# The first layer norm of a two-layer graph kernel folded into a centred weight and a degree scale

**Profile.** One profiled execution on the slowest core, in us unless ns is written; L12 is line 12 of the kernel. 1 busy time (PEld: TensorE's weight loads), 2 busy tenths in 40 slices (PEclk: granted clock), 3 DMA queues, 4 the chain that ended last, 5 costly groups with the idle time before them and its releaser, 6 DMA issues.

```text
span 457.3 us, 9843 instructions
## 1 busy us (share of the span) xinstructions
PE 425.9 (93%) x3220; PEld 404.8 (89%) x3220; DVE 415.6 (91%) x1072; ACT 327.1 (72%) x709; POOL 380.6 (83%) x719
## 2 busy tenths in 40 slices
PE   2689999999999999999999999999999999999742
PEld 2678999999999999999999999999999999999741
DVE  1878999999999999999999999999999999999741
ACT  3456667777787777777787778777787778776542
POOL 4547789999989899999989899999989999986533
PEclk9899999999999999999999999999999999999965
DMA  7711111222221122222221122222221121000002
GB/s 219 206 44 32 29 40 47 70 70 70 72 69 38 33 69 69 69 69 69 69 51 41 47 69 69 69 69 69 69 48 36 57 70 47 26 23 25 23 24 69
DMA packets 45465, 28.04 MB, mean 61 GB/s; under 512 B 19072, under 2 KB 44800, under 8 KB 45440
## 3 DMA queue, kind: packets, MB, share of 16 engines
q1 hardware_dynamic: 45440, 27.73, 21.8%
HBM read 19.33 MB, written 8.39 MB: 61 GB/s over the span
## 4 chain that ended last, share of the span: by engine, by line
PE 90%; DVE 4%; DMA 2%; SPq 1%; POOL 1%; ACT 1%; issue 1%; ACTq 0%; POOLq 0%
PE ps L637 82%; PE ps L729 3%; PE ps L736 3%; DMA x<-in_L_gnn_beta_dram 2%; PE ps L721 1%; DVE y L497 1%; DVE bn_y L512 0%; DVE vlo L526 0%; DVE xdlo L594 0%; PE ps L662 0%; POOL rs_o L335 0%; DVE th L453 0%; POOL res L328 0%; DVE out_t L453 0%; DVE Hb L548 0%
## 5 line engine op out<-in xcount | busy, mean ns | idle before, releaser
L320 POOL TENSOR_TENSOR hwlo<-hw,hwhi 128x512 fp32r<-128x512 f32 x32 | 45.3, 1417 | 10.9 <-ACT hwhi L374 10.9
L328 POOL TENSOR_TENSOR res<-x,th 128x512 f32<-128x512 f32 x32 | 41.5, 1298 | 8.4 <-ACT th L382 8.4
L440 ACT ACTIVATE x<-y,nb_y,rs_y 128x256 f32<-128x256 f32 x64 | 35.0, 594 | 18.0 <-POOL nb_y L298 17.9
L594 DVE SCALAR_TENSOR_TENSOR xdlo<-x,sc,xdhi 128x256 fp32r<-128x256 f32 x64 | 44.0, 728 | 2.0 <-ACT xdhi L369 2.0
L324 POOL TENSOR_TENSOR xlo<-x_t,xhi 128x512 fp32r<-128x512 f32 x32 | 44.1, 1379 | 0.0
L386 ACT ACTIVATE v<-z 128x512 f32<-128x512 f32 x32 | 20.3, 633 | 31.0 <-DVE z L602 31.0
L637 PE MATMUL ps<-Ghi,vhi 128*128 128x256 f32 x256 | 40.7, 281 | 1.4 <-DVE vlo L526 1.3
L637 PE MATMUL ps<-W1hi,uhi 128*128 128x512 f32 x128 | 40.2, 395 | 0.9 <-DVE ulo L566 0.9
L637 PE MATMUL ps<-Ghi,vlo 128*128 128x256 f32 x256 | 40.8, 282 | 0.0
L637 PE MATMUL ps<-Glo,vhi 128*128 128x256 f32 x256 | 40.8, 282 | 0.0
L637 PE MATMUL ps<-W1lo,uhi 128*128 128x512 f32 x128 | 40.3, 397 | 0.0
(11 more groups left out here) (120 smaller groups left out, 1577.6 us busy)
## 6 DMA issues: line engine op xcount, KB each, us to landing
adj_t<-in_adj_dram SPq DMA_DIRECT2D x32, 256.0 KB, 3.6
x_t<-in_x_dram SPq DMA_DIRECT2D x32, 256.0 KB, 3.0
out_dram<-out_t SPq DMA_DIRECT2D x32, 256.0 KB, 3.0
wd_t<-in_adj_dram SPq DMA_DIRECT2D x64, 1.0 KB, 2.0
z<-in_L_gnn_W_dram SPq DMA_DIRECT2D x2, 512.0 KB, 5.7
b_b<-in_L_gnn_b_dram SPq DMA_DIRECT2D x2, 256.0 KB, 5.3
x<-in_L_gnn_gamma_dram SPq DMA_DIRECT2D x1, 256.0 KB, 5.9
x<-in_L_gnn_beta_dram SPq DMA_DIRECT2D x1, 256.0 KB, 6.9
```

The lines of the kernel that those rows point to most:

```text
L320: nc.gpsimd.tensor_tensor(hwlo[:, j2], hw[:, j2], hwhi[:, j2].bitcast(F32), ALU.subtract).then_inc(g_w, 1)
L328: nc.gpsimd.tensor_tensor(res[:, j2], x1[:, j], th[:, j2], ALU.add).then_inc(g_res, 1)
L440: last = nc.scalar.activation(x1[:, j, c], y[:, j2, c], ACT.Identity, bias=nb_y[:, j2, c:c + 1], scale=rs_y[:, j2, c:c + 1])
L594: last = nc.vector.scalar_tensor_tensor(xdlo[:, j2, c], x1[:, j, c], sc[:, j, 2 + c:3 + c], xdhi[:, j2, c].bitcast(F32), ALU.mult, ALU.sub ...
```

**Timings so far.**

- median of 3 runs: 457.49 us (456.07 to 458.85)
- profiled execution, span: 457.3 us
- TensorE busy: 425.9 us (93%)
- VectorE busy: 415.6 us (91%)
- GpSimd busy: 380.6 us (83%)
- ScalarE busy: 327.1 us (72%)
- share of TensorE in the chain that ended last: 90%

**Task.**

```python
def _layernorm(x, axis=-1, eps=1e-05):
    m = jnp.mean(x, axis=axis, keepdims=True)
    v = jnp.var(x, axis=axis, keepdims=True)
    return (x - m) / jnp.sqrt(v + eps)

# layer 0, H = (adj != 0)
h = jax.nn.relu(hypergraph_conv(x, adj, W1, b1))
h = layer_norm(h, gamma, beta)
y = hypergraph_conv(h, adj, W2, b2)      # Dn * (H Be H^T (h W2^T)) + b2
x = _layernorm(x + (y + x))
# layer 1, norm = dinv * max(A, I) * dinv
h = jnp.einsum('bnf,fo->bno', x, W)
agg = jnp.einsum('bnm,bmo->bno', norm, h)
x = _layernorm(x + jnp.tanh(agg + b))
```

**Modification.** The first norm is never written. With a mean taken out of each column of W (Wc = W - column mean over its rows), a constant in a row of the input of the second layer's product drops out, so that the mean of y needs no subtraction there; rstd is multiplied onto the degree scale in two columns (rd_y). The residual of the second layer is y*rstd + tanh, in which a row lacks its mean, which the last norm takes out. y is kept at half scale: xb = x + b2/2, b1 and the mask of Dn are halved, and eps is a quarter in both norms' statistics. The xb pass goes from VectorE to GpSimd, the residual from GpSimd to VectorE. y has four buffers, x1 is gone. Before the slots a two-matmul mean of W, its subtraction and the halving of two biases are added.

```diff
@@ gpsimd
-                    nc.gpsimd.tensor_tensor(ve_y[:, j2], ag_y[:, j2, :, 1], eps[:], ALU.add).then_inc(g_ey, 1)
-                    nc.gpsimd.tensor_tensor(nm_y[:, j2], ag_y[:, j2, :, 0], minus[:], ALU.mult)
+                    nc.gpsimd.tensor_tensor(ve_y[:, j2], ag_y[:, j2, :, 1], eps4[:], ALU.add).then_inc(g_ey, 1)
                     pool.wait_ge(g_ey, g + 1)
-                    nc.gpsimd.tensor_tensor(rs_y[:, j2], ve_y[:, j2], half_pow[:, 2:4], ALU.pow).then_inc(g_ry, 1)
+                    nc.gpsimd.tensor_tensor(rs_y[:, j], ve_y[:, j2], half_pow[:, 2:4], ALU.pow).then_inc(g_ry, 1)
                     pool.wait_ge(g_ry, g + 1)
-                    nc.gpsimd.tensor_tensor(nb_y[:, j2], nm_y[:, j2], rs_y[:, j2], ALU.mult).then_inc(g_nby, 1)
+                    nc.gpsimd.tensor_tensor(rd_y[:, j2], sc[:, j, 2:4], rs_y[:, j], ALU.mult).then_inc(g_rdy, 1)
...
-                if live(t, -2):
-                    g, j, j2 = t - 2, (k + 2) % 4, k % 2
-                    pool.wait_ge(a_th, g + 1)
-                    nc.gpsimd.tensor_tensor(res[:, j2], x1[:, j], th[:, j2], ALU.add).then_inc(g_res, 1)
+                once(t, 0, wait_halved)
+                if live(t, 0):
+                    g, j, j2 = t, k, k % 2
+                    if live(g, -2):
+                        pool.wait_ge(v_y, g - 1)
+                    nc.gpsimd.tensor_tensor(xb[:, j2], x_t[:, j], b2_b[:], ALU.add).then_inc(g_xb, 1)
@@ scalar
-                    act.wait_ge(a_x1, g + 1)
-                    for c in range(CT):
-                        last = nc.scalar.activation(xdhi[:, j2, c], x1[:, j, c], ACT.Copy, scale=sc[:, j, 2 + c:3 + c])
+                    act.wait_ge(g_rdy, g + 1)
+                    for c in range(CT):
+                        last = nc.scalar.activation(xdhi[:, j2, c], y[:, j, c], ACT.Copy, scale=rd_y[:, j2, c:c + 1])
...
-                if live(t, 0):
-                    g, j, j2 = t, k, k % 2
-                    act.wait_ge(g_nby, g + 1)
-                    for c in range(CT):
-                        last = nc.scalar.activation(x1[:, j, c], y[:, j2, c], ACT.Identity, bias=nb_y[:, j2, c:c + 1],
-                                                    scale=rs_y[:, j2, c:c + 1])
-                    last.then_inc(a_x1, 1)
@@ vector
+            def centre_w():
+                dve.wait_ge(p_wm, 1)
+                for f in range(DT):
+                    last = nc.vector.tensor_tensor(Wc[:, f], Wn[:, f], ps[:, M_BANK, 0:D], ALU.subtract)
+                last.then_inc(v_wc, 1)
...
-                if live(t, 0):
-                    g, j, j2 = t, k, k % 2
-                    nc.vector.scalar_tensor_tensor(xb[:, j2], x_t[:, j], 2.0, b2_b[:], ALU.mult, ALU.add).then_inc(v_xb, 1)
...
-                        last = nc.vector.scalar_tensor_tensor(xdlo[:, j2, c], x1[:, j, c], sc[:, j, 2 + c:3 + c],
+                        last = nc.vector.scalar_tensor_tensor(xdlo[:, j2, c], y[:, j, c], rd_y[:, j2, c:c + 1],
                                                               xdhi[:, j2, c].bitcast(F32), ALU.mult, ALU.subtract)
...
                     nc.vector.tensor_tensor(Slo[:, j], ps[:, S_BANK[0]:S_BANK[0] + 2, 0:C], Shi[:, j].bitcast(F32),
                                             ALU.subtract).then_inc(v_s, 1)
+                once(t, -1, centre_w)
+                if live(t, -2):
+                    g, j, j2 = t - 2, (k + 2) % 4, k % 2
+                    dve.wait_ge(a_th, g + 1)
+                    for c in range(CT):
+                        last = nc.vector.scalar_tensor_tensor(res[:, j2, c], y[:, j, c], rs_y[:, j, c:c + 1],
+                                                              th[:, j2, c], ALU.mult, ALU.add)
+                    last.then_inc(v_res, 1)
                 if live(t, 1):
                     g, j, j2 = t + 1, (k + 1) % 4, (k + 1) % 2
                     dve.wait_ge(p_r0, g + 1)
@@ tensor
+                pe.wait_ge(s_wb, 4 * 16)
+                for f in range(DT):
+                    last = nc.tensor.matmul(ps[:, M_BANK, 0:D], f_mean[:], Wn[:, f], start=(f == 0), stop=(f == DT - 1))
+                last.then_inc(p_wm, 1)
```

More of the change, by code:

```diff
@@ L90, in bass_resnorm_graph_layers @@
         eps = sb("eps", [P, CT])
+        eps4 = sb("eps4", [P, CT])
+        f_mean = sb("f_mean", [P, P])
         minus = sb("minus", [P, CT])
@@ L102, in bass_resnorm_graph_layers @@
         b2_b = sb("b2_b", [P, CT, D])
+        Wc = sb("Wc", [P, DT, D])
         bL_b = sb("bL_b", [P, D])
@@ L134, in bass_resnorm_graph_layers @@
         xb = sb("xb", [P, 2, CT, D])
[L135 to L138, removed]
+        y = sb("y", [P, 4, CT, D])
+        bn_y, ag_y, rs_y = sb("bn_y", [P, 2, CT, 6]), sb("ag_y", [P, 2, CT, 2]), sb("rs_y", [P, 4, CT])
+        ve_y, rd_y = sb("ve_y", [P, 2, CT]), sb("rd_y", [P, 2, CT])
         xdhi, xdlo = sb("xdhi", [P, 2, CT, D], F32R), sb("xdlo", [P, 2, CT, D], F32R)
@@ L149, in bass_resnorm_graph_layers @@
         Gn, Bn = (buf[:].rearrange("p b t d -> p b (t d)") for buf in (th, out_t))
-        gamma_b, beta_b = (x1[:, q].rearrange("p t d -> p (t d)") for q in range(2))
+        gamma_b, beta_b = (y[:, q].rearrange("p t d -> p (t d)") for q in range(2))
         b_sq = res[:, 0].rearrange("p t d -> p (t d)")[:, 0:2 * P].rearrange("p (o m) -> p o m", m=P)
@@ L156, in bass_resnorm_graph_layers @@
         Y_BANK, A_BANK, W_BANK, HT_BANK = 5, 4, 7, 1
-        G_BANK, B_BANK = (4, 5), 6
+        G_BANK, B_BANK, M_BANK = (4, 5), 6, 7
         psHT = ps[:, HT_BANK, 0:C].bitcast(BF16)
@@ L181, in bass_resnorm_graph_layers @@
             sem(n) for n in ("relu_done0", "relu_done1", "v_hi0", "v_hi1", "hw_hi"))
-        a_xd, a_z, a_th, a_x1, a_o = (
-            sem(n) for n in ("xd_hi", "z_hi", "tanh_done", "x1_ready", "out_ready"))
+        a_xd, a_z, a_th, a_o = (
+            sem(n) for n in ("xd_hi", "z_hi", "tanh_done", "out_ready"))
         v_h, v_sc, v_s, v_at, v_u = (
@@ L192, in bass_resnorm_graph_layers @@
             sem(n) for n in ("o_stats", "hw_biased", "y_summed", "xd_lo", "z_lo"))
-        v_a, v_xb = (
-            sem(n) for n in ("agg_biased", "xb_ready"))
+        v_a, v_res, v_bh, v_wc = (
+            sem(n) for n in ("agg_biased", "residual", "biases_halved", "w_centred"))
+        p_wm = sem("w_mean_in_psum")
         g_ev, g_ey, g_eo, g_cnt, g_be = (
@@ L201, in bass_resnorm_graph_layers @@
             sem(n) for n in ("dn_ready", "x_lo", "v_rstd", "hw_lo", "y_rstd"))
-        g_nby, g_res, g_ro, g_nbo = (
-            sem(n) for n in ("y_shift", "residual", "o_rstd", "o_shift"))
+        g_rdy, g_xb, g_ro, g_nbo = (
+            sem(n) for n in ("y_rstd_dinv", "xb_ready", "o_rstd", "o_shift"))
         block = ctx.enter_context(nc.Block())
@@ L249, in slot @@
                     if live(g, -4):
-                        sp.wait_ge(v_xb, g - 3)
+                        sp.wait_ge(g_xb, g - 3)
                     load_x(g, j)
@@ L269, in _ @@
             nc.gpsimd.memset(minus[:], -1.0).then_inc(s_id, 1)
+            nc.gpsimd.memset(eps4[:], EPS / 4).then_inc(s_id, 1)
+            nc.gpsimd.memset(f_mean[:], 1.0 / D).then_inc(s_id, 1)
             nc.gpsimd.memset(HBhi[:, :, :, C + 1:C + 2].bitcast(F32), 1.0).then_inc(s_id, 1)
@@ L275, in _, with wait_halved @@
                                     pattern=[[-1, P]], channel_multiplier=1).then_inc(s_id, 1)
-            pool.wait_ge(s_id, 9)
+            pool.wait_ge(s_id, 11)
             nc.gpsimd.tensor_copy(ident_bf[:], ident[:]).then_inc(s_id, 1)
+            def wait_halved():
+                pool.wait_ge(v_bh, 2)
             def slot(t, k):
@@ L290, in slot @@
                 if live(t, -1):
-                    g, j2 = t - 1, (k + 1) % 2
+                    g, j, j2 = t - 1, (k + 3) % 4, (k + 1) % 2
                     pool.wait_ge(v_agy, g + 1)
-                    nc.gpsimd.tensor_tensor(ve_y[:, j2], ag_y[:, j2, :, 1], eps[:], ALU.add).then_inc(g_ey, 1)
-                    nc.gpsimd.tensor_tensor(nm_y[:, j2], ag_y[:, j2, :, 0], minus[:], ALU.mult)
+                    nc.gpsimd.tensor_tensor(ve_y[:, j2], ag_y[:, j2, :, 1], eps4[:], ALU.add).then_inc(g_ey, 1)
                     pool.wait_ge(g_ey, g + 1)
-                    nc.gpsimd.tensor_tensor(rs_y[:, j2], ve_y[:, j2], half_pow[:, 2:4], ALU.pow).then_inc(g_ry, 1)
+                    nc.gpsimd.tensor_tensor(rs_y[:, j], ve_y[:, j2], half_pow[:, 2:4], ALU.pow).then_inc(g_ry, 1)
                     pool.wait_ge(g_ry, g + 1)
-                    nc.gpsimd.tensor_tensor(nb_y[:, j2], nm_y[:, j2], rs_y[:, j2], ALU.mult).then_inc(g_nby, 1)
+                    nc.gpsimd.tensor_tensor(rd_y[:, j2], sc[:, j, 2:4], rs_y[:, j], ALU.mult).then_inc(g_rdy, 1)
                 if live(t, 0):
@@ L301, in slot @@
                     pool.wait_ge(v_agv, g + 1)
-                    nc.gpsimd.tensor_tensor(ve_v[:, j2], ag_v[:, j2, :, 1], eps[:], ALU.add).then_inc(g_ev, 1)
```

(36 more changed lines are left out.)

**Outcome.** Run time went up by 10.1%.

The changed kernel took 503.85 us in the median of four runs (502.34 to 505.25), the kernel before 457.34 us beside it. The ratio is 1.101, with a 95% interval of 1.098 to 1.104: 46.5 us more. The profiled execution has a span of 500.5 us.

The account below looks back on a forecast made before the run. The prediction took TensorE and VectorE as both full in the steady slots. It summed 457.5 + 14 (steady part) - 2 (filling and draining) = 469.5 us, shaded to 468 us, range 455.5 to 482 us.

Parts of the forecast that it names:

- Where the loss would sit: VectorE in the steady slots: the new pair stands ahead of the z pass, delaying TensorE's transposes; 0.5 us a graph.
- The size: Whole kernel: 0.5 us a graph over 28 graphs, 14 us in the steady part, 468 us in all.
- a full wait in every graph: VectorE's new residual pair behind a running GpSimd pass each graph: 2.0 us a pair, 28 us over the steady part.
- The new pair was charged 1.5 us: VectorE just after Slo: 1.5 us a pair, between 0.95 without and 2.0 with a full wait each graph.
- The xdlo pair was left as it was: VectorE's xdlo passes, 0.754 us in the mean, served as model for the new pair; the sum gave them no term.
- 0.2 us of slack a graph: VectorE in the steady slots: 0.2 us free in a 12.9 us graph, taken off its 0.7 us of added work.
- Filling and draining: Both ends of the kernel: lose a 1.2 us ScalarE pair and a GpSimd pass, gain short preparation; 2 us off.
- ScalarE's freed passes: ScalarE in each graph: two passes writing the first norm go, 2 x 0.594 us; nothing on the full engines waits for them.
- The way to the other side: Steady slots: new pair never waits (0.95 us), TensorE keeps the period, only the shorter drain shows; 455 us; chance of faster 0.13.

**Why the prediction was right or wrong.**

The main cause: the two VectorE passes that add y*rstd and tanh (the residual pair) read two SBUF tiles each, and the change put them where GpSimd runs 128x512 passes that read SBUF too. There the pair takes 1.90 us a graph instead of 0.87. The two VectorE passes that write xdlo, the low part of the scaled y (the xdlo pair), also read two SBUF tiles. They now meet hwlo, GpSimd's pass for the low part of the layer's first product, in every slot instead of every second one. VectorE was full, so the slot grew from 12.93 to 14.52 us. With the residual pair moved to the place of VectorE's old xb pass (one slot later), and nothing else, the kernel took 456.86 us instead of 503.85, beside 456.46 us for the kernel before.

**Where the loss would sit: right in part.** The forecast put it on VectorE, in the new pair ahead of the z pass, and said that TensorE's transposes of v would wait for it. They do, 1.38 us in each slot. That a third of the loss would sit in the xdlo pair it did not say. It read the wait behind a GpSimd pass from the longest xdlo passes (1.56 us against a median of 0.475); cutting GpSimd's x+b2/2 pass alone brought the residual passes from up to 1.51 us to at most 0.475 us, and the time to 473.4 us in its one execution.

**The size: wrong.** It said 14 us in the steady part, which measured 44.5, and 468 us in all, with 482 us as the upper end. Its own case of a full wait in every graph, 28 us, gives 457.5 + 28 - 2 = 483.5 us, so the range left out even this case, which itself is 20 us short of the measured time. Three terms failed:

- The new pair was charged 1.5 us, as if it waited in half of the slots. It measured 1.90 us in the mean (39.8 us in 21 slots). The order of work repeats with each slot, and here the pair met a GpSimd pass in every one. VectorE's own new work came to 1.90 - 0.80 = 1.10 us, not 0.7.
- The xdlo pair was left as it was, at 1.39 us (31.9 us in 23 slots). It measured 1.92 us: before, it met GpSimd's hwlo pass in 11 of 23 slots, and now in every one. That is 0.53 us a graph that the sum put at nothing, about 15 us in the whole. With the x+b2/2 pass cut, hardly more than this term was left, and the kernel was still 17 us slower than before.
- 0.2 us of slack a graph was taken off. None was to be had: 1.10 + 0.53 = 1.63 us of new busy time lengthened the slot by 1.59 us. VectorE's busy share was 98.45% before and 98.6% after, so the gaps between its passes stayed when it set the pace.

Together that is 1.59 us instead of 0.5 us a slot, and over 28 slots 44.5 us instead of 14. The remaining 2 us of the loss were not traced to a pass.

**Filling and draining: not shown.** It took 2 us off for the passes that the drain loses. With the fold alone, the residual on GpSimd (without its factor rstd) and the x+b2/2 pass on VectorE at their old places, the kernel took 455.97 us against 456.61, a ratio of 0.999 (0.996 to 1.001), so any such gain is below what these runs resolve.

**ScalarE's freed passes: right that nothing full waits for them.** The fold alone freed 1.0 us a graph of ScalarE, and the time stayed within 0.4% of before.

**The way to the other side** was that the pair never waits and the time is 455 us. In the place that the change gave it, it always waits. In the place of the old VectorE pass it waits little (1.06 us a pair), the pace is TensorE's and the time 456.86 us, so this rival's mechanism was sound and its condition was the position.

**Why the xdlo pair meets hwlo in every slot.** The traces narrow this down. Ahead of the xdlo pair VectorE runs the pass on the diagonal of HT, and its start, counted from the start of hw, sorts the slots. Of the slots from 100 to 400 us in all seven traces, the 68 in which the xdlo pair stayed free have it at 0.78 to 0.79 us, and the 86 in which the pair met hwlo have it at 0.84 to 0.97 us, while hwlo comes 1.59 to 1.64 us after hw in each of them. In the changed kernel it is 0.97 us in all 21 slots, and there HT's pass waits for the TensorE product ahead of it (until 202.69 us in the slot that was read). Of the second xdlo pass and hwlo the one that starts first, to within 0.02 us, does not wait. With nothing but the two passes traded between the engines and the norm as before, the kernel took 501.05 us and the xdlo pair 1.92 us. The wait of the residual pair is not needed for it: with the x+b2/2 pass cut, HT's pass still started 0.97 us after hw. With the residual pair moved it starts at 0.78 us and the xdlo pair is free in all 23 slots.

What stays open is why TensorE ends that product 0.2 us later against hw when the residual pair stands behind the Slo pass, where the change put it; no run tried this shift by itself.

**What to carry to other kernels.**

- Before a pass is given to VectorE or GpSimd, look at what the other one runs at that moment. If both read SBUF, and VectorE two tiles, the price of the pass is nearly its own length plus what is left of the other's: the same pair took 0.87 us, or 1.90 us with 1.22 us left of GpSimd's pass at its start.
- In a kernel whose slots repeat, a collision is periodic. Let the range hold a collision in every slot and in none, not only their average, and see which other pairs the new order shifts into it.
- Busy time of VectorE can be waiting. Compare shortest, median and longest of one form; two kinds of lengths for one shape are the sign.

**What the runs showed of the hardware that was not expected.**

- Equal passes of VectorE came in two kinds of length: residual passes of 0.47 us at least and 1.51 us at most beside a 1.29 us GpSimd pass, and of 0.468 to 0.475 us, all of them, with that pass cut.
- The end of a wait is regular: in the slots from 100 to 400 us of all seven traces, each of the 195 residual, xdlo and Hb passes that waited for a GpSimd pass ended 0.28 us after it (0.277 to 0.287).
- The wait goes both ways: GpSimd's hwlo pass takes 1.29 to 1.35 us where VectorE's xdlo pair waits for it, and 1.52 to 1.59 us where the xdlo pair came first.
- VectorE's Hb pass, a tensor_scalar with one SBUF tile in and bf16 out, took 0.81 us beside GpSimd's HBlo pass (with GpSimd's x+b2/2 pass moved later) and 0.43 us in the changed kernel, so a pass with a single SBUF input can wait too. The Trainium skill, "SBUF — State Buffer", section "Who interferes with whom", names fast two-port forms of tensor_scalar as contending; the trace agrees, with these 0.38 us.
